# Spreading the next image's projections, scalings and transpositions differently behind the heads of an attention stage

**Profiler page.** One profiled execution on the slowest core, in us unless ns is written; L12 is line 12 of the kernel. 1 busy time (PEld: TensorE's weight loads), 2 busy tenths in 40 slices (PEclk: granted clock), 3 DMA queues, 4 the chain that ended last, 5 costly groups with the idle time before them and its releaser, 6 DMA issues. The chain is left out here.

```text
span 2164.7 us, 31212 instructions
## 1 busy us (share of the span) xinstructions
PE 1900.8 (88%) x11768; PEld 1639.7 (76%) x11768; DVE 1211.3 (56%) x1671; ACT 855.2 (40%) x1164; POOL 770.5 (36%) x505
## 2 busy tenths in 40 slices
PE   4789999998927998998998899959999999999997
PEld 4788888888926786777777777748787877877876
DVE  7999999899933655557465555632413314134141
ACT  5553443455124564466465545612222212222121
POOL 3222222123143543445354334514333333243332
PEclk9899999999958989999997899979999999999999
DMA  9122212112021000200110010033000000000000
GB/s 144 71 91 77 110 45 91 72 45 118 1 88 53 21 14 8 80 14 21 51 37 21 7 53 21 21 128 128 20 1 19 19 0 19 0 19 20 1 10 11
DMA packets 32211, 95.87 MB, mean 44 GB/s; under 512 B 18630, under 2 KB 18758, under 8 KB 26569
## 3 DMA queue, kind: packets, MB, share of 16 engines
q1 hardware_dynamic: 31500, 89.80, 13.0%
q10 hardware_dynamic: 576, 4.19, 0.5%
HBM read 81.37 MB, written 24.15 MB: 49 GB/s over the span
## 5 line engine op out<-in xcount | busy, mean ns | idle before, releaser
L445 PE MATMUL conv<-w_hi,x_hi 128*128 128x368 f16 (+5 forms) x1320 | 358.8, 281 | 8.8 <-POOL w_lo L191 4.6
L445 PE MATMUL conv<-w_lo,x_hi 128*128 128x368 f16 (+5 forms) x1320 | 359.2, 281 | 0.0
L445 PE MATMUL conv<-w_hi,x_lo 128*128 128x368 f16 (+5 forms) x1320 | 357.5, 280 | 0.0
L760 POOL TENSOR_TENSOR probs<-probs,mask 128x512 f32<-128x512 f32 x128 | 178.5, 1400 | 281.8 <-ACT probs L841 281.7
L1042 PE MATMUL mixed<-v,probs 128*128 128x65 f32 x1536 | 226.6, 304 | 22.5 <-POOL probs L760 14.6
L1042 PEld LDWEIGHTS mixed<-v,probs 128*128 128x128 f32 x1536 | 210.1, 217 | 39.4 <-POOL probs L760 16.1
L1216 POOL TENSOR_TENSOR ha_lo<-raw_c,ha_hi 128x512 fp32r<-128x512 f32 x128 | 164.9, 1288 | 209.5 <-DVE ha_hi L1266 209.5
L1254 ACT ACTIVATE raw_c<-ring,sh 128x512 f32<-128x512 f32 x128 | 88.1, 688 | 372.6 <-PE ring L1351 372.5
L1351 PE MATMUL ring<-ha_hi,wh 128*128 128x512 f32 x512 | 208.9, 408 | 16.9 <-POOL ha_lo L1216 16.9
L1351 PE MATMUL ring<-ha_lo,wh 128*128 128x512 f32 x512 | 206.7, 404 | 0.0
L445 PEld LDWEIGHTS conv<-w_hi,x_hi 128*128 128x128 f16 x1320 | 193.0, 146 | 17.4 <-issue 9.6
(11 more groups left out here) (141 smaller groups left out, 3907.1 us busy)
## 6 DMA issues: line engine op xcount, KB each, us to landing
xt<-x_columns_in SPq DMA_DIRECT2D x12, 1163.0 KB, 5.1
xp<-x_patches_in SPq DMA_DIRECT2D x12, 1152.0 KB, 5.1
hidden_words<-hidden_weights_in SPq DMA_DIRECT2D x8, 1408.0 KB, 9.1
words<-hidden_words SPq DMA_DIRECT2D x32, 352.0 KB, 3.1
wh<-hidden_words SPq DMA_DIRECT2D x2, 4096.0 KB, 21.2
tokens<-result ACTq DMA_DIRECT2D x4, 1024.0 KB, 3.9
hn<-tokens SPq DMA_DIRECT2D x4, 1024.0 KB, 5.4
h<-tokens SPq DMA_DIRECT2D x4, 1024.0 KB, 7.5
```

The source lines that it names most:

```text
L445: ins = pe.matmul(out, xs[:, c, RI - 1 - i:RI - 1 - i + NR, :, x].rearrange("p r g -> p (r g)"), w, start=(t == 0), stop=(t == len(terms) ...
L760: pool.tensor_tensor(diag, diag, both, ALU.mult).then_inc(s_mask, 1)
```

**Starting point.**

| what | value |
| --- | --- |
| time, median of 3 runs | 2177.25 us (2175.13 to 2180.91) |
| profiled execution, span | 2164.7 us |
| TensorE busy (matmul) | 1900.8 us, 88% |
| VectorE busy | 1211.3 us, 56% |
| ScalarE busy | 855.2 us, 40% |
| GpSimd busy | 770.5 us, 36% |

**Computes.**

```python
def attention(tokens):                       # 16 images x 256 tokens x 256 features
    x = rmsnorm(tokens, norm_w)
    q = (x @ Wq).reshape(b, n, 16, 64)
    k, v = split(x @ Wkv)                    # 8 heads of 64 each
    q = l2norm(q) * (q_gamma + 1) * 8        # one root per token and head
    k = l2norm(k) * (k_gamma + 1) * 8
    sim = tanh(q @ k.T / 50) * 50 / 8        # two query heads share a key head
    attn = softmax(where(causal, -max, sim))
    return concat_heads(attn @ v, summed over the 2 query heads) @ Wout
```

**Patch.** One table is edited. `scale` 0 goes from the end of slot 2 to the beginning of slot 3; `make` 8 from slot 3 to slot 4, where `make` 9 and then `make` 7 (the values of block 1) stand; `make` 10 and 11 follow `scale` 1 in slot 5; `make` 13 goes from slot 7 to slot 6. The order of the first image (`first_order`) does not use the table and stays. Because the bank, the semaphore counts and the order on each engine are derived from the list, they follow.

```diff
 SLOTS = (
     [("make", 0), ("make", 1), ("make", 2)],
     [("sum", 0), ("root", 0), ("make", 4)],
-    [("make", 5), ("make", 6), ("scale", 0)],
-    [("sum", 1), ("root", 1), ("make", 3), ("make", 8)],
-    [("make", 9), ("make", 10)],
-    [("make", 11), ("make", 7), ("scale", 1)],
-    [("make", 12)],
-    [("make", 13), ("make", 14), ("make", 15)],
+    [("make", 5), ("make", 6)],
+    [("scale", 0), ("sum", 1), ("root", 1), ("make", 3)],
+    [("make", 8), ("make", 9), ("make", 7)],
+    [("scale", 1), ("make", 10), ("make", 11)],
+    [("make", 12), ("make", 13)],
+    [("make", 14), ("make", 15)],
 )
```

**Outcome.** Run time went up by 0.54%.

The changed kernel took 2184.14 us (median of 8 runs, 2181.13 to 2192.32) against 2176.18 us for the kernel before (8 runs, 2159.84 to 2180.91). The ratio is 1.0054, with a 95% interval of 1.0029 to 1.008: slower by half a per cent, where 2145 us and 1.4% faster had been forecast.

What follows compares the result with a forecast made beforehand. TensorE was taken to set the pace, held mostly by transpositions waiting for scaled keys. Shorter waits -24 us, returning clock -17 us and later sums and masks +9 us gave -32 us: 2145 us, range 2112 to 2176 us.

Steps and rivals of the forecast that it cites:

- TensorE sets the pace: From 690 to 1420 us TensorE is busy 649.56 us, held mostly by transpositions waiting for scaled keys, 41.9 us.
- the first block's transposition would lose about 2 of its 3.16 us: At transposition 8: about 2 us saved per long wait, 12 of 19 waits taken as long, 24 us in all.
- the first block's scaling would start some 1 us later: On VectorE in slot 3: scaling stands behind the read of that slot's mix, so starts some 1 us later.
- 9 us are given back by later sums and by masks behind the root: Second block: later sums, and a root on GpSimd pushing the mask behind it, cost an estimated 9 us.
- 17 us of clock coming back: On TensorE: full clock returns behind perhaps five of the shortened waits, 3.4 us each, 17 us gained.
- The strongest way to the other side: Slot 3: scaling beside sum 1 delays root 1, mask and second scaling; 15 images lose 1 us net each: 2192 us.

**Why the prediction was wrong.**

The prediction was 2145 us and faster; measured were 2184.14 us against 2176.18 us, a ratio of 1.0054 (1.0029 to 1.008).

**The main cause** is the new place of one step, the scaling of the first token block (scale 0), which went behind the next head's mix on VectorE and in front of the second block's sum. With it alone put back, all else as changed, the kernel took 2153.62 us, 30.5 us less; with it alone moved in the kernel before, the time rose to 2192.18 us, 1.0107 of the kernel before. The half of the change that was meant to gain does gain: with transposition 8 (the first of block 0) alone moved one head later the kernel took 2162.78 us, 0.9944. So the change pairs a half that gains with a half that costs more.

**How it costs.** In the changed kernel the second block's scaling starts in the instant in which GpSimd ends the power of its norms, or up to 1.3 us behind it, in 12 of 15 images together with the masks that were held up behind that power. It then takes 4.6 to 5.6 us instead of 2.4 us, and transposition 12 (the first of block 1) behind it waits 2.4 to 3.0 us; before the change this befell 6 of 15 images. With the masks of three heads cut to 8 columns, which leaves out a part of the causal mask, and power and order unchanged, the scaling took 2.5 us and the waits at transposition 12 fell from 34.3 us to 8.2 us. The changed order was then ahead of the old one (2111.46 us against 2128.3 us), but not by its waits: TensorE still idled 7.0 us more in it (14.4 us more with full masks) and stood at the lower clock 33.4 us less. So the collision is shown as the cause of the longer waits at transposition 12, and as about half of the added idle time, not as the whole loss. Of what the old place of scale 0 gave back, too, only 7.8 us of the stage were idle time; 26.1 us were busy time, with 75.0 us less at the lower clock. The place of the second block's scaling within its slot is a small part at most: with it put behind the two key transpositions of block 0 again, the kernel took 2179.0 us, an interval that overlaps the changed kernel's, and the waits at transposition 12 were 35.2 us.

Step by step:

- *That TensorE sets the pace and its wait for the scaled keys is the thing to shorten (41.9 us, 19 times).* Right that it was the largest wait; it was about half of the 80.4 us that TensorE idled in those 730 us.
- *That the first block's transposition would lose about 2 of its 3.16 us.* Right for one wait: in the same image it is 1.06 us after. The number of such waits was mis-sized. I took 12 of 19 as long ones of this kind, 24 us; a count by step shows 7 long ones at transposition 8, all in the seven images at a group's edge, and the gain was 12.1 us (21.9 to 9.8 us). In the eight images inside a group there was no wait at all before, and in five of them there is one of 0.7 to 0.8 us after. The other waits belonged to transposition 12 of the second block, which the change made worse. A row that sums over a source line had been read as one wait, and one image as typical of all. The 2.31 us of the queries' scaling, read as its cost, were 1.21 us stretched by masks.
- *That the first block's scaling would start some 1 us later.* Counted from the end of that block's last projection of queries and keys, it starts 1.3 us later in five images at a group's edge (4.5 and 6.1 us in the other two) and 3.3 us later in all eight inside a group.
- *That the second block's sums come no earlier and its scaling's new place is worth little, so that 9 us are given back by later sums and by masks behind the root.* This is the step that failed, with its term of 9 us, for which no working was given: transposition 12 lost 14.6 us and the mixes 12.9 us, 27.5 us in all, three times as much. The mixes' share goes with the later transposition 8 (alone moved, it makes them wait 41.4 us against 22.5 us before; with scale 0 alone moved they wait 9.5 us). Counted in the same way, the second block's sums come 0.6 to 1.3 us later in the eight inner images and 0.6 to 1.5 us earlier in five of the seven at a group's edge; what counts for transposition 12 is what the scaling runs against. Before, it stood behind a late read on VectorE in six images until the masks were through (3.6 to 4.5 us behind the power's end, and it took 2.4 us in those); in the changed kernel it meets the masks in these six too. Transposition 12 went from 19.7 to 34.3 us.
- *17 us of clock coming back.* None came: the time at the lower level (1.2 GHz) in the traces went from 164.1 to 184.4 us, and busy time from 676.5 to 682.0 us. The waits went from one place to another and did not become fewer. By the traces, -12.1 + 27.5 - 1.0 (all other idle) + 5.5 = 19.9 us, and the stage grew by 19.8 us. The medians lie only 8 us apart, since the traced execution before was 10 us shorter than its median; so how much of the timed difference is clock stays open.
- *The strongest way to the other side,* scaling and sum together on VectorE, a later root, masks held up, each image 1 us worse: it came in part. The scaling and the sum stand together and held masks cost, but in four of the six images in which transposition 12 newly got a long wait the sum came earlier, not later. It had been priced as lateness; what was measured is the collision. That its 2192 us were nearer to the 2184.14 us than the forecast is partly luck.

What stays open is why the kernel with scale 0 put back stands at the low clock only 109.4 us, though TensorE idles 87.0 us in it and 80.4 us before. In its trace the falls are mostly short, before the change mostly longer; 41.4 of the 54.7 us less lie in the eight images inside a group, where the idle time differs by only 2.8 us, and which waits call for a long fall no run here isolates. Open too is how much the other moves are worth (0.9944 for one part, 0.9911 with them, and the intervals overlap).

**What to carry to other kernels.**

A long operation on an engine that has other regular work (here a power of 4.2 us on GpSimd) leaves a burst behind it, and whatever it releases runs beside that burst; if the two engines hinder each other, give the released work a place where the burst is over, or take the regular work off that engine. In a list that all engines walk through, moving a step for the sake of one consumer also moves it against its neighbours on its own engine: move the consumer alone first. And split a row of waits by step and by image before it is multiplied by a gain: here the image that was read stood for seven of 15.

**What the runs showed of the hardware.**

- VectorE and GpSimd hold each other up: an operation on the keys takes 0.68 us alone and up to 1.77 us beside a mask, a mask 1.27 us alone and up to 2.26 us beside a scaling; a sum with one input stays at 1.74 us. Where both have several operations in a row they end by turns.
- A shorter stage can have more idle time: with scale 0 put back the stage was 14.0 us shorter than before with 6.6 us more idle time, because TensorE spent 54.7 us less at its lower clock.
- A mask of 32 instead of 512 elements takes about 0.25 us on GpSimd in most cases, a fifth of the 1.27 us of the full one. One that started 0.15 us behind a scaling of 1.27 us took 1.23 us and ended 0.1 us behind it.
